# Expert tiles of an adaLN transformer block: up projections with stationary weights, and weights fetched for each tile

### What does this kernel compute?

```python
h = layernorm(x) * (1 + ca) + sa                  # x: 8 x 512 x 128, f32
x = x + ga * attention(h, Wq, Wk, Wv, Wo)         # 16 heads of 8, causal
h = layernorm(x) * (1 + cb) + sb
# mixture of experts on h: 4096 tokens, E = 8, top 2, D = 128, F = 512
l1 = einsum('te,td,edf->tf', expert_onehot, sorted_hidden, w0)
l2 = einsum('te,td,edf->tf', expert_onehot, sorted_hidden, w1)
l3 = einsum('te,tf,efd->td', expert_onehot, silu(l1) * l2, wo)
x = x + gb * sum_over_top2(unsort(l3) * weights)
```

### Which lines change?

The up projections take the weights as the stationary operand, 128 x 128 at a time, and the transposed rows as the moving one, so `l1` and `l2` come out with the features on the partitions. The transposes `it` and the two copies of their results are gone. The weights `w0`, `w1` are no longer kept in SBUF: SyncE reads the tile's expert number and fetches both matrices (256 KB each) into one of two buffers, when the matmuls of two tiles before have read it. The transposed rows and `y` have two PSUM buffers instead of one.

```diff
+            def fetch(j, par):
+                e = sp.value_load(expert_i[0:1, bass.ds(j, 1)], min_val=0, max_val=E - 1)
+                for w, (src, used) in enumerate(((w0, s_l1_mm), (w1, s_l2_mm))):
+                    if not (isinstance(j, int) and j < 2):
+                        apart(sp, j - 1)
+                        sp.wait_ge(used, j - 1)
+                    sp.dma_start(w_now[:, par, w, :], src[bass.ds(e, 1)].rearrange("o d f -> d (o f)"))\
+                        .then_inc(s_w_in[w][par], 16)
+            sp.wait_ge(s_routed, 1)
+            for j in range(3):
+                fetch(j, j % 2)
+            with sp.Fori(1, MAX_TILES // 2) as i:
+                fetch(2 * i + 1, 1)
+                fetch(2 * i + 2, 0)
...
             def gate_up(j, par):
...
-            def it_out(j, par):
-                dve.wait_ge(s_it_mm, j + 1)
-                dve.wait_ge(s_y_mm, met(j - 1))
-                dve.tensor_copy(inter_t[:, par, 0:F // 2], misc[:, 0:F // 2]).then_inc(s_it_out, 1)
...
             def x_tr(j, par):
                 pe.wait_ge(s_tile_in[par], met(tile_count(j, par)))
-                pe.wait_ge(s_xt_out, met(j))
-                pe.transpose(x_ps, x_tile[:, par, :], ident[:, :]).then_inc(s_x_mm, 1)
+                pe.wait_ge(s_xt_out, met(j - 1))
+                pe.transpose(x_ps[par], x_tile[:, par, :], ident[:, :]).then_inc(s_x_mm, 1)
...
+            def wide(dst, w, j, par):
+                for c in range(FC):
+                    ins = pe.matmul(dst[:, c * P:(c + 1) * P], w_now[:, par, w, c * P:(c + 1) * P], x_t[:, par, :],
+                                    start=True, stop=True)
+                return ins
-            def l1(j, par, e):
+            def l1(j, par):
+                pe.wait_ge(s_w_in[0][par], met(tile_count(j, par)))
                 pe.wait_ge(s_xt_out, j + 1)
                 pe.wait_ge(s_silu_ffn, met(j - 1))
-                pe.matmul(l1_ps[par], x_t[:, par, :], w0_sb[:, bass.ds(e * F, F)], start=True, stop=True)\
-                    .then_inc(s_l1_mm, 1)
+                wide(l1_ps[par], 0, j, par).then_inc(s_l1_mm, 1)
...
-            def it(j, par):
-                ...
-                for c in range(FC):
-                    half, at = (misc, pv)[c * 2 // FC], c % (FC // 2) * P
-                    ins = pe.transpose(half[:, at:at + P], inter[:, par, c * P:(c + 1) * P], ident[:, :])
-                ins.then_inc(s_it_mm, 1)
+            def y(j, par, e):
                 pe.wait_ge(s_gu_out, j + 1)
+                pe.wait_ge(s_y_out, met(j - 1))
                 for c in range(FC):
+                    ins = pe.matmul(y_ps[par], inter[:, par, c * P:(c + 1) * P],
                                     w2_sb[:, bass.ds((e * FC + c) * D, D)], start=(c == 0), stop=(c == FC - 1))
```

More of the change, by code:

```diff
@@ L173, in adaln_block @@
         x_tile, x_t = part(2, D), part(2, P)
-        silu_sb, inter, inter_t = part(2, F), part(2, F), part(2, F)
+        w_now = rep[:, 3 * E * F * 2:3 * E * F * 2 + 2 * TOP * F * 2].bitcast(F32)\
+            .rearrange("p (s w f) -> p s w f", s=2, w=TOP)
+        silu_sb, inter = part(2, F), part(2, F)
         y_sb = part(2, D)
@@ L226, in adaln_block @@
         slot_sums = s_ps[2][:, 0, 0:2 * MAX_TILES].rearrange("p (s n) -> p s n", s=2)
-        x_ps, y_ps = s_ps[0][:, 0, 0:P], s_ps[1][:, 0, 0:D]
+        x_ps, y_ps = [s_ps[0][:, 0, 0:P], pv[:, 0:P]], [s_ps[1][:, 0, 0:D], misc[:, 0:D]]
         s_const_made = sem("const_made")
@@ L303, in adaln_block @@
         s_tile_in = [sem(f"tile_in{i}") for i in range(2)]
+        s_w_in = [[sem(f"w{w}_in{i}") for i in range(2)] for w in range(2)]
         s_x_mm = sem("x_mm")
@@ L309, in adaln_block @@
         s_gu_out = sem("gu_out")
-        s_it_mm = sem("it_mm")
-        s_it_out = sem("it_out")
-        s_it_half = sem("it_half")
         s_y_mm = sem("y_mm")
@@ L707, in x_out @@
                 act.wait_ge(s_l2_mm, met(j - 1))
-                act.copy(x_t[:, par, :], x_ps).then_inc(s_xt_out, 1)
+                act.copy(x_t[:, par, :], x_ps[par]).then_inc(s_xt_out, 1)
             def silu(j, par):
@@ L713, in silu @@
                 act.activation(silu_sb[:, par, :], l1_ps[par], ACT.Silu).then_inc(s_silu_ffn, 1)
[L715 to L718, removed]
             def y_out(j, par, stored):
@@ L722, in y_out @@
                 act.wait_ge(s_y_stored[par], stored * 16)
-                act.copy(y_sb[:, par, :], y_ps).then_inc(s_y_out, 1)
+                act.copy(y_sb[:, par, :], y_ps[par]).then_inc(s_y_out, 1)
             x_out(0, 0)
@@ L730, in two_tiles @@
                 silu(2 * i + 1, 1)
-                it_half(2 * i, 0)
                 x_out(2 * i + 2, 0)
@@ L734, in two_tiles @@
                 silu(2 * i + 2, 0)
-                it_half(2 * i + 1, 1)
                 if not last:
@@ L743, in _ @@
             two_tiles(MAX_TILES // 2 - 1, last=True)
-            it_half(MAX_TILES - 1, 0)
             y_out(MAX_TILES - 1, 0, MAX_TILES // 2)
@@ L1047, in gate_up @@
                 dve.wait_ge(s_silu_ffn, j + 1)
-                dve.wait_ge(s_it_mm, met(j - 1))
+                dve.wait_ge(s_y_mm, met(j - 1))
                 dve.tensor_tensor(inter[:, par, :], l2_ps[par], silu_sb[:, par, :], ALU.mult)\
                     .then_inc(s_gu_out, 1)
-            def it_out(j, par):
-                dve.wait_ge(s_it_mm, j + 1)
-                dve.wait_ge(s_y_mm, met(j - 1))
-                dve.tensor_copy(inter_t[:, par, 0:F // 2], misc[:, 0:F // 2]).then_inc(s_it_out, 1)
             gate_up(0, 0)
             def two_tiles(i):
-                it_out(2 * i, 0)
                 gate_up(2 * i + 1, 1)
-                it_out(2 * i + 1, 1)
                 gate_up(2 * i + 2, 0)
@@ L1067, in _ @@
                 two_tiles(i)
-            it_out(MAX_TILES - 1, 0)
             def gated_sum(b):
@@ L1300, in expert, with l2 @@
                 return pe.value_load(expert_i[0:1, bass.ds(j, 1)], min_val=0, max_val=E - 1)
-            def l1(j, par, e):
+            def wide(dst, w, j, par):
[5 more added lines that the diff above has]
+                pe.wait_ge(s_w_in[0][par], met(tile_count(j, par)))
                 pe.wait_ge(s_xt_out, j + 1)
                 pe.wait_ge(s_silu_ffn, met(j - 1))
-                pe.matmul(l1_ps[par], x_t[:, par, :], w0_sb[:, bass.ds(e * F, F)], start=True, stop=True)\
-                    .then_inc(s_l1_mm, 1)
-            def l2(j, par, e):
+                wide(l1_ps[par], 0, j, par).then_inc(s_l1_mm, 1)
+            def l2(j, par):
+                pe.wait_ge(s_w_in[1][par], met(tile_count(j, par)))
                 pe.wait_ge(s_gu_out, met(j - 1))
-                pe.matmul(l2_ps[par], x_t[:, par, :], w1_sb[:, bass.ds(e * F, F)], start=True, stop=True)\
-                    .then_inc(s_l2_mm, 1)
-            def it(j, par):
+                wide(l2_ps[par], 1, j, par).then_inc(s_l2_mm, 1)
+            def y(j, par, e):
                 pe.wait_ge(s_gu_out, j + 1)
-                pe.wait_ge(s_it_out, met(j))
-                pe.wait_ge(s_it_half, met(j))
+                pe.wait_ge(s_y_out, met(j - 1))
                 for c in range(FC):
-                    half, at = (misc, pv)[c * 2 // FC], c % (FC // 2) * P
-                    ins = pe.transpose(half[:, at:at + P], inter[:, par, c * P:(c + 1) * P], ident[:, :])
-                ins.then_inc(s_it_mm, 1)
[L1322 to L1325, removed]
-                for c in range(FC):
-                    ins = pe.matmul(y_ps, inter_t[:, par, c * P:(c + 1) * P],
+                    ins = pe.matmul(y_ps[par], inter[:, par, c * P:(c + 1) * P],
                                     w2_sb[:, bass.ds((e * FC + c) * D, D)], start=(c == 0), stop=(c == FC - 1))
                 ins.then_inc(s_y_mm, 1)
-            pe.wait_ge(s_experts_in, 3 * 16)
+            pe.wait_ge(s_experts_in, 16)
             pe.wait_ge(s_routed, 1)
@@ L1334, in _ @@
             first = expert(0)
-            l1(0, 0, first)
-            l2(0, 0, first)
+            l1(0, 0)
+            l2(0, 0)
             x_tr(1, 1)
@@ L1343, in two_tiles @@
                     j = 2 * i + k
-                    l1(j, par, e[k])
-                    it(j - 1, 1 - par)
-                    l2(j, par, e[k])
+                    l1(j, par)
+                    l2(j, par)
                     if not (last and k == 2):
@@ L1365, in _ @@
             two_tiles(MAX_TILES // 2 - 1, [pe.snap(reg, min_val=0, max_val=E - 1) for reg in kept], last=True)
-            it(MAX_TILES - 1, 0)
             y(MAX_TILES - 1, 0, expert(MAX_TILES - 1))
```

### What does the profiler show before the change?

One profiled execution on the slowest core, in us unless ns is written; L12 is line 12 of the kernel. 1 busy time (PEld: TensorE's weight loads), 2 busy tenths in 40 slices (PEclk: granted clock), 3 DMA queues, 4 the chain that ended last, 5 costly groups with the idle time before them and its releaser, 6 DMA issues. The chain is left out here.

```text
span 732.6 us, 15377 instructions
## 1 busy us (share of the span) xinstructions
PE 624.7 (85%) x4356; PEld 352.3 (48%) x4357; DVE 436.2 (60%) x1721; ACT 352.7 (48%) x820; POOL 276.6 (38%) x391
## 2 busy tenths in 40 slices
PE   2368999999989999999999944699999999999910
PEld 1124445455454445455455433366666666666610
DVE  5376778879786798797778457233333333333337
ACT  1005566666665666566566612244444444444432
POOL 4232232334322333243202010365565565665525
PEclk9999999999998999999999965899999999999965
DMA  7635225052340430604300019011111111111166
GB/s 247 173 69 128 49 63 128 3 121 72 74 119 5 93 97 24 153 17 101 91 3 2 17 24 331 22 45 39 43 39 39 39 41 42 39 39 43 32 183 173
DMA packets 38396, 56.11 MB, mean 77 GB/s; under 512 B 6984, under 2 KB 30536, under 8 KB 37056
## 3 DMA queue, kind: packets, MB, share of 16 engines
q1 hardware_dynamic: 33792, 46.05, 23.9%
q0 software_dynamic: 4544, 9.32, 4.2%
HBM read 39.79 MB, written 15.16 MB: 75 GB/s over the span
## 5 line engine op out<-in xcount | busy, mean ns | idle before, releaser
L912 DVE CUSTOM_DVE_ANT_0 masked_s<-s_ps,mask_s 128x256 bf16<-128x256 f32 (+3 forms) x512 | 227.5, 487 | 80.2 <-PE s_ps L1137 76.0
L657 ACT ACTIVATE work<-t_ps 128x512 f32<-128x512 f32 (+2 forms) x384 | 197.8, 529 | 134.2 <-PE t_ps L1153 133.5
L1151 PE MATMUL t_ps<-rep 75*128 75x256 bf16 (+3 forms) x512 | 146.1, 311 | 13.0 <-DMA rep<-max_t 3.8
L1137 PE MATMUL s_ps<-rep 72*128 72x256 bf16 (+3 forms) x512 | 138.6, 317 | 14.2 <-issue 11.6
L1153 PE MATMUL t_ps<-mask_t,ident_b 128*128 128x128 bf16 x512 | 104.7, 223 | 0.0
L594 POOL DMA_INDIRECT work<-h_scr,token_i x71 | 68.8, 969 | 94.1 <-PE s_ps L1294 68.1
L1055 DVE COPY work<-misc_ps 128x256 f32<-128x256 f32 x71 | 30.1, 424 | 121.4 <-PE pv_ps L1319 121.4
L1151 PEld LDWEIGHTS t_ps<-rep 75*128 75x128 bf16 x512 | 49.5, 99 | 100.0 <-ACT work L657 69.6
L1165 PE MATMUL pv_ps<-work,v_aug 128*9 128x512 f32 (+3 forms) x1024 | 94.8, 445 | 0.0
L601 POOL DMA_INDIRECT y_scr<-work,pair_i x71 | 70.0, 986 | 31.2 <-ACT work L723 29.1
L1327 PEld LDWEIGHTS s_ps<-rep,work 128*128 128x128 f32 x568 | 68.9, 191 | 22.3 <-issue 22.3
(11 more groups left out here) (174 smaller groups left out, 773.4 us busy)
## 6 DMA issues: line engine op xcount, KB each, us to landing
rep<-q_scr SPq DMA_DIRECT2D x21, 384.0 KB
rep<-k_scr SPq DMA_DIRECT2D x7, 1152.0 KB
rep<-in_L_ffn_w SPq DMA_DIRECT2D x2, 2048.0 KB, 12.3
rep<-y_scr SPq DMA_DIRECT2D x16, 256.0 KB, 5.1
q_scr<-split_area SPq DMA_DIRECT2D x24, 128.0 KB, 2.4
k_scr<-split_area SPq DMA_DIRECT2D x24, 128.0 KB, 7.9
mod_rows<-mod_scr SPq DMA_DIRECT2D x1, 2944.0 KB, 9.2
h_scr<-h SPq DMA_DIRECT2D x8, 256.0 KB, 2.4
```

The lines of the kernel that those rows point to most:

```text
L657: act.activation(probs[:, slot, heads[0]:heads[-1] + 1, KT_AT[kt]:KT_AT[kt] + KT_W[kt]], t_ps[u % T_BANKS][:, 0, 0:len(heads) * KT_W[kt]] ...
L912: ins = dve.tensor_tensor_reduce(masked_s[:, u % S_BANKS, i * w:(i + 1) * w], s_ps[u % S_BANKS][:, 0, i * w:(i + 1) * w], mask_s[:, SEQ - ...
L1137: ins = pe.matmul(at, q_rep[par][0:PROD, hd, qt * P:(qt + 1) * P], k_rep[par][0:PROD, hd, 0:w], start=True, stop=True)
L1151: pe.matmul(at, k_rep[par][0:ROWS, hd, kt * P:(kt + 1) * P], q_rep[par][0:ROWS, hd, kt * P:SEQ], start=True, stop=True)
```

### How fast was the old version?

| what | value |
|---|---|
| median of 3 runs (lowest, highest) | 727.32 us (725.73, 732.67) |
| profiled execution: its own time, its span | 734.51 us, 732.6 us |
| TensorE busy over the span (weight loads) | 624.7 us, 85% (352.3 us, 48%) |
| VectorE, ScalarE, GpSimd busy | 436.2, 352.7, 276.6 us |
| window 500:600 us (tile stage): TensorE, VectorE, ScalarE, GpSimd busy | 99.27, 34.58, 43.38, 60.15 us |
| same window: granted clock, share of DMA engines, GB/s | 1.00, 0.13, 41 |
| 18 us slice with the load of all experts (about 458 us): GB/s | 331 |
| window 710:720 us (results read back): share of DMA engines, GB/s | 1.14, 300 |

### Faster or slower?

Run time went down by 3.9%.

The kernel after takes 700.72 us (median of 4 runs, 696.93 to 703.16), the kernel before 729.08 us (median of 4 runs, 725.73 to 732.67; the three of them that were known before the change have a median of 727.32). The ratio is 0.961 (95% interval 0.954 to 0.967): 28 us less.

A forecast was written before the change was run, and what follows sets the result against it. TensorE was taken to bound the tile stage: 0.30 us less over 71 tiles saves 21 us, the last tile's end about 1, so 727.3 - 22 = 705; plus 3 us of stalls gives 708 us, range 700 to 727.

The forecast's parts named there:

- The limit: Tile stage: TensorE is the limit, busy 99.27 of the 100 us from 500 to 600, at granted clock 1.00.
- The sum per tile: New tile: 0.93 x 3 + 0.10 = 2.89 us, 0.30 less; 71 tiles save 21 us.
- the price of the passes: New l1 and l2, each eight passes of 128 columns with weight loads: y's 0.93 us instead of 0.86, adding 0.14.
- The base: Tile stage of the kernel before: a tile takes 3.19 us, from 619.42 to 622.61.
- The 3 us for stalls by the fetches: Whole kernel: 3 us added, as an estimate, for stalls that the fetches cause now and then, giving 708 us.
- The slack of the fetches: Weight fetches: 4.9 us from buffer free to l1's start; landing expected in about 3 us, at about 226 GB/s.
- Its row for a busy chip: 256 KB transfers by SyncE: landed in 5.1 us where sixteen were in flight at 300 GB/s.
- The slower side: Tile stage: fetches land in 6 us, period 3.47 us, kernel 747 us; slower by over 1% given 0.12.
- The end of the last tile: After the last tile: the transpose and its copy were exposed, about 1 us more saved, as an estimate.
- The work that left VectorE and ScalarE: Tile stage: the copies that go from VectorE and ScalarE were not at the limit.

### Why was the prediction right, and where its terms were off?

- **The limit.** It said that TensorE alone sets the tile stage, 99.27 us busy in 100. That held. The main cause of the 28 us is that the four transposes of each tile, 0.44 us of TensorE, are no longer done: with nothing but them put back, and no copy or wait behind them, a tile went from 2.79 to 3.23 us and the kernel from 700.7 to 728.4 us, level with before (ratio 1.000, 0.996 to 1.004).

- **The sum per tile.** It priced the new tile at 2.89 us, a gain of 0.30. Measured from l1 of tile 1 to l1 of tile 70 it is 2.81 against 3.24, a gain of 0.43. The first of two mis-sized terms is the price of the passes. A float32 matmul stands in the trace as two passes; eight passes of 128 columns with a weight load each were priced at 0.93 us, from one y in front of an l1. Its neighbour took 0.90, and back to back the eight take 0.89 to 0.90, 0.11 us less for the three groups. So the narrow form costs 0.03 us more than the two passes of 512 columns (0.86), not 0.07. The Trainium skill, "TensorE: Matmul & The Clock Gate", in "LDWEIGHTS (loading the stationary operand)", gives a load of 128 columns as 128 / 1.2 = 107 ns, and in "Step-by-step: what each phase is for" lets it run while the matmul before is still at work. By that rule an estimate for eight is 0.85 us, and the trace agrees within 0.04 us, with eight passes in 0.89 us and the loads busy for the whole stage. This doesn't show that the loads set the pace, as the same number of columns takes 0.86 us with only two loads.

- **The base.** The second term: it took 3.19 us from one tile of before. The mean is 3.24, because each sixth tile took 3.56 us, where TensorE's loop turns. That stall of 0.39 us, ten times and in part twice more, nearly all went as well (one of 0.4 us is left): some 4 us that the prediction didn't have. It went with y's wait for a copy. In the kernel with the transposes put back, which has no stall, an idle copy on VectorE that y waits for brought 0.3 us back at each sixth tile. That TensorE's sequencer runs ahead when no wait holds it is the likely reason and isn't shown. It wasn't the weights' address in a register: with the fetches alone in the kernel before, which give l1 a fixed address, the turn still cost 0.4 us and the kernel took 729.7 us. It wasn't code being loaded either, with one packet on the instruction queues over nine such turns. The Trainium skill, "TensorE: Matmul & The Clock Gate", in "Architectural detail: the array is 16× 32×32, not 1× 128×128", gives TensorE's queue a depth of 64. That fits a sequencer which runs ahead, and no run here shows the depth.

- **The 3 us for stalls by the fetches.** Too much. With only two tiles' weights fetched and the others' fetches left out the kernel took 699.35 us, and the intervals of the two ratios overlap (0.951 to 0.964 against 0.954 to 0.967). The times alone don't bound the cost to less than a few us. In the profiles the stage is 1.3 us longer with the fetches, and 0.5 us of that is one tile that ran at the lower granted clock (0.50). So by one profile of each the fetches cost at most 0.8 us.

- **The slack of the fetches.** It said that a fetch is hidden if it lands within 4.9 us, and expected about 3 us at 226 GB/s. Measured: 2.9 us in the median, 3.7 at most, and 234 GB/s. Its row for a busy chip was read too strongly: the sixteen transfers of 5.1 us were issued over 12 us (702.1 to 714.2), so about five were in flight at a time, as an estimate from these times, and not sixteen. SyncE needs 0.34 us per issue, two in 2.79 us. The slower side was tried by fetching everything twice, in one run: the DMA engines went to 0.98 of their time and 331 GB/s, a tile to 3.53 us and the kernel to 753.7 us. The Trainium skill, "DMA: Bandwidth & Descriptors", in "Specifications", puts the limit of HBM at about 358 GB/s for a core; the mean of 334 GB/s in that stage stays below it, while single slices of 6 us show up to 391. An estimate by that figure is 0.66 MB / 358 GB/s = 1.8 us a tile, well under TensorE's 2.79.

- **The rest.** The end of the last tile was put 1 us shorter, and from its l1 to the end of the span it is 1.2. The work that left VectorE and ScalarE was said to be off the path, and so it was. The second PSUM buffers, of which the prediction said nothing, are worth nothing that shows: with one each the kernel took 698.0 us and the typical tile 2.79.

Together: 0.30 a tile forecast, 0.13 more measured, of which 0.10 is the price of the passes (0.11, less 0.01 for the x_tr), 0.05 the base, and 0.02 goes back for a few longer tiles. It forecast a saving of 19 us and 28 were measured. The kernel came out 7 us below the forecast and only 0.7 us inside the fast edge of the range, with one of its four runs (696.93) outside. The cause was right; that the size stayed in the range was partly luck.

### What carries over to other kernels?

When TensorE is the limit and a product has to be transposed before the next matmul, see whether making the weights the stationary operand gives the product already transposed: here eight narrow passes cost 0.03 us more than two wide ones, and the four transposes that they save are 0.44 us. Moving traffic into the stage cost next to nothing here, as it both landed within the slack of its buffer (3.7 us against 4.9) and fitted the DMA engines' rate (234 GB/s). Check both: twice the fetches turned a gain of 28 us into a loss of 26. Take the period of a loop from all its turns and not from one iteration, and remember that a wait which is met in time can still cost at the loop's turn.

### What did the runs show of the hardware?

A wait on TensorE that delays no ordinary tile (the copy ends 0.43 us before the matmuls start) came with 0.30 us lost at each turn of the loop, and the same program with a wait met 2.4 us earlier turns with no gap at all: 3.23 us in every tile. The kernel after, whose wait is met 2.0 us earlier, still lost 0.4 us at one of its turns, and why isn't shown. In the lists of waits this time stands as "issue", or not at all. The passes of float32 matmuls of 512 columns and of 128 columns with a weight load each take almost the same time per column: 0.86 us for two of 512, 0.89 us for eight of 128.
